# Window attention: another order of maxima, exponentials, copies and transposes on three engines

**Profile.** One profiled execution on the slowest core, in us unless ns is written; L12 is line 12 of the kernel. 1 busy time (PEld: TensorE's weight loads), 2 busy tenths in 40 slices (PEclk: granted clock), 3 DMA queues, 4 the chain that ended last, 5 costly groups with the idle time before them and its releaser, 6 DMA issues. The chain is left out here.

```text
span 1411.1 us, 38230 instructions
## 1 busy us (share of the span) xinstructions
PE 1362.4 (97%) x13900; PEld 1159.9 (82%) x13900; DVE 1073.2 (76%) x2349; ACT 920.4 (65%) x1874; POOL 802.5 (57%) x882
## 2 busy tenths in 40 slices
PE   6999999999998999999999999999999999989998
PEld 5788887898997888888899988887777878768886
DVE  6888897664547888895755669776999999978775
ACT  4666665565553556555655557786788888778775
POOL 3767766412104676663743437776666666637774
PEclk9999999999999999999999999999999999999999
DMA  6100000100001000000410010000000000000001
GB/s 218 50 3 1 0 2 2 38 1 0 1 1 61 2 3 0 1 2 2 126 40 16 0 43 1 1 0 2 2 2 0 0 0 0 1 1 16 31 30 46
DMA packets 21182, 26.36 MB, mean 19 GB/s; under 512 B 1985, under 2 KB 19137, under 8 KB 20929
## 3 DMA queue, kind: packets, MB, share of 16 engines
q1 hardware_dynamic: 20768, 24.61, 5.4%
q10 hardware_dynamic: 288, 0.07, 0.0%
HBM read 20.48 MB, written 4.19 MB: 17 GB/s over the span
## 5 line engine op out<-in xcount | busy, mean ns | idle before, releaser
L560 DVE TENSOR_TENSOR ffn_h_lo<-ffn_h,ffn_h_hi 128x512 fp32r<-128x512 f32 x112 | 87.6, 782 | 120.3 <-ACT ffn_h_hi L779 120.3
L778 ACT ACTIVATE ffn_h<-ffn_hp,c_b 128x512 f32<-128x512 f32 x112 | 77.2, 689 | 145.3 <-PE ffn_hp L881 144.8
L560 DVE TENSOR_TENSOR ternary_ffn_h_lo<-ternary_ffn_h,ternary_ffn_h_hi 128x512 fp32r<-128x512 f32 x128 | 105.6, 828 | 64.6 <-ACT ternary_ffn_h_hi L779 64.4
L1294 POOL TENSOR_TENSOR ret_qk<-ret_qk,ret_qk_sin 128x512 f32<-128x512 f32 x64 | 93.5, 1461 | 96.7 <-DVE ret_qk_sin L1401 96.7
L2292 POOL TENSOR_TENSOR win_rms<-win_sq_sum,win_minus_half 128x20 f32<-128x20 f32 x30 | 106.3, 3542 | 62.1 <-DVE win_sq_sum L2411 59.0
L894 PE MATMUL ternary_ffn_yp<-down_ternary,ternary_ffn_h_hi 128*128 128x256 f32 x512 | 130.7, 288 | 1.0 <-DVE ternary_ffn_h_lo L560 1.0
L894 PE MATMUL ternary_ffn_yp<-down_ternary,ternary_ffn_h_lo 128*128 128x256 f32 x512 | 127.5, 282 | 0.0
L894 PE MATMUL ffn_yp<-down_hi,ffn_h_hi 128*128 128x256 f32 x448 | 127.5, 284 | 0.0
L894 PE MATMUL ffn_yp<-down_hi,ffn_h_lo 128*128 128x256 f32 x448 | 125.0, 279 | 0.0
L894 PE MATMUL ffn_yp<-down_lo,ffn_h_hi 128*128 128x256 f32 x448 | 124.9, 279 | 0.0
L456 POOL TENSOR_TENSOR ternary_ffn_h_sq<-ternary_ffn_h_sq 128x512 f32<-128x512 f32 x61 | 92.2, 1519 | 30.9 <-ACT ternary_ffn_h_sq L788 27.1
(11 more groups left out here) (336 smaller groups left out, 4655.7 us busy)
## 6 DMA issues: line engine op xcount, KB each, us to landing
staging<-in_w SPq DMA_DIRECT2D x4, 1024.0 KB, 6.4
ffn_x_in<-in_x SPq DMA_DIRECT2D x8, 512.0 KB, 3.7
X<-in_x SPq DMA_DIRECT2D x7, 512.0 KB, 8.1
out<-X SPq DMA_DIRECT2D x7, 512.0 KB, 2.9
staging<-in_wqkv SPq DMA_DIRECT2D x2, 768.0 KB, 4.7
rotary<-in_rotary SPq DMA_DIRECT2D x1, 1024.0 KB, 7.2
staging<-in_w_up SPq DMA_DIRECT2D x1, 1024.0 KB, 5.2
staging<-in_w_down SPq DMA_DIRECT2D x1, 1024.0 KB, 7.7
```

The costliest lines, as they stand in the source:

```text
L560: nc.vector.tensor_tensor(h_lo[:, m % R, :], h[:, m % R, :], h_hi[:, m % R, :].bitcast(F32), ALU.subtract).then_inc(h_ready, 1)
L778: nc.scalar.activation(h[:, m % R, :], hp[m % 2][:, :], fn, bias=bias)
L1294: nc.gpsimd.tensor_tensor(whole_, whole_, qk_sin[:, r, :, :, :], ALU.add).then_inc(qk_done, 1)
```

**Old kernel.**

| what | value |
|---|---|
| median of three runs | 1413.55 us (1413.16 to 1413.99) |
| the profiled execution | 1412.88 us, span 1411.1 us |
| TensorE / VectorE / ScalarE / GpSimd busy over the span | 97% / 76% / 65% / 57% |
| the same in 1100 to 1130 us, inside the attention | 29.78 / 28.76 / 24.96 / 20.22 us of 30.00 |
| granted TensorE clock in that stretch | 1.00 |
| probability transposes `wa_tp` | first at 990.7, last at 1252.1 us |
| rotation on VectorE, one tile | products 0.48 and 0.55 us, sum 0.48 us |
| one group's maximum / statistics / copy of group 0 | 0.68 / 0.42 / 0.69 us |

**Computes.**

```python
def _L0_attn_b_ref(x, Wq, Wk, Wv, Wo, q_gain, pair_mix):
    H, KVH, HD, WINDOW = 16, 4, 16, 64
    q, k, v = heads(x @ Wq.T), heads(x @ Wk.T), heads(x @ Wv.T)
    q, k = rotary(rms_norm(q)), rotary(rms_norm(k))
    q = q * q_gain
    k_full, v_full = repeat(k, 4), repeat(v, 4)          # 16 query heads on 4 key heads
    mask = (pos[:, None] >= pos[None, :]) & (pos[:, None] - pos[None, :] < WINDOW)
    scores = where(mask, q @ k_full.T / 4.0, -inf)
    y = softmax(scores) @ v_full
    y = einsum('bpitd,poi->bpotd', pairs(y), pair_mix)
    return merge(y) @ Wo.T

x = x + _L0_attn_b_ref(_layernorm(x), ...)
```

**Change tried.** The instructions stay the same; their order on three engines changes. On VectorE the division comes ahead of the input's low part, the fourth maximum (group 2) directly behind the other three, the rotation ahead of group 0's copy, and the statistics behind that copy, next to their aggregate. On ScalarE the first exponential (group 0) comes ahead of the copy of group 3's transpose and of the output's high part, and the third exponential (group 1) ahead of `columns_out`. On TensorE the lowering of group 0 comes ahead of the transposes of group 3 and of the outputs, the transpose of group 0 ahead of the weighted sum, and the output product ahead of the next input's transposes.

```diff
 VectorE
+                    if live(n - 6, NT) and not final_tile(n - 5):
+                        divide(n - 6, k - 6)
                     if fresh(n - 2):
                         input_low(n - 2, k - 2)
-                    if live(n - 6, NT) and not final_tile(n - 5):
-                        divide(n - 6, k - 6)
...
                         row_max(n - 4, 3)
+                        row_max(n - 4, 2)
                     if fresh(n - 1):
                         normalise(n - 1, i, k, 1)
                     if live(n - 6, NT):
                         output_low(n - 6)
-                    if live(n - 4, NT):
-                        row_max(n - 4, 2)
...
-                    if fresh(n) and not at_start(n - 4):
-                        statistics(n, i, k)
+                    if live(n - 2, NT) and not made(n - 2, 2):
+                        rotate(n - 2, i, k, 2)
                     if live(n - 4, NT) and not final_tile(n - 4):
                         probs_copy(n - 4, 0)
-                    if at_start(n - 4):
+                    if fresh(n):
                         statistics(n, i, k)
-                    if live(n - 2, NT) and not made(n - 2, 2):
-                        rotate(n - 2, i, k, 2)
-                    if fresh(n):
                         aggregate(n, k)
 ScalarE
+                    first_, second, third, fourth = exponentials(n - 4)
+                    if live(n - 4, NT):
+                        exponential(n - 4, first_)
                     if live(n - 5, NT) and not final_tile(n - 5):
                         probs_out(n - 5, 3)
                     if live(n - 6, NT):
                         output_high(n - 6)
-                    first_, second, third, fourth = exponentials(n - 4)
-                    if live(n - 4, NT):
-                        exponential(n - 4, first_)
...
                         exponential(n - 4, second)
+                        exponential(n - 4, third)
                     if live(n - 5, NT):
                         columns_out(n - 5)
                     if live(n - 4, NT):
-                        exponential(n - 4, third)
                         exponential(n - 4, fourth)
 TensorE
+                    if here:
+                        lower(n - 4, 0)
                     if past:
                         transpose_probs(n - 5, 3)
                     if six:
                         transpose_outputs(n - 6)
-                    if here:
-                        lower(n - 4, 0)
...
                     if here:
                         lower(n - 4, 1)
+                    if here and not final_tile(n - 4):
+                        transpose_probs(n - 4, 0)
                     if past:
                         weighted(n - 5, k - 5)
...
-                    if here:
-                        transpose_probs(n - 4, 0)
+                    if six:
+                        out_product(n - 6)
                     if fresh(n - 1):
                         transposes(n - 1, k - 1)
-                    if six:
-                        out_product(n - 6)
                     if past:
                         transpose_back(n - 5)
```

**Outcome.** New time over old: 1.0051, so slower.

The changed kernel takes 1421.35 us (median of 4 runs, 1420.12 to 1421.62) beside 1413.77 us for the kernel before on the same chip: a ratio of 1.0051, 95% interval 1.0034 to 1.0069, or 7.6 us more.

What follows compares the result with a forecast made beforehand. The prediction took a loop through TensorE and ScalarE to bound the step, no engine being at its limit by itself. Saving 0.2 us over some 29 steady tiles, 5.8 us, took 1413.55 to about 1407.8; predicted 1408.0 us, range 1402.0 to 1413.5.

Steps and rivals of the forecast that it cites:

- VectorE isn't the limit: Steady window attention: VectorE was taken not to bound the step, so filling its wait by the fourth maximum was priced at nothing.
- the two waits on its own results: New VectorE self-waits, rotation on copy and aggregate on statistics: estimated 0.1 us each, paid for by VectorE's filled wait.
- idle time of 0.3 us a tile: VectorE's wait for the output's high part, 8.3 us in 28 tiles, to be filled by the fourth maximum.
- The loop that sets the step: Claimed loop of the 8.55 us tile: last exponential, next masks and scores, transposes, projection, ScalarE's squares, remaining exponentials.
- the masks' wait: TensorE waiting at the next tile's masks for this tile's last exponential: 4.5 us in 27 tiles.
- The lowering fills a gap behind the query transpose: On TensorE, group 0's lowering falls into about 0.2 us of idle time, bringing the projection about 0.2 us earlier.
- The strongest way to the other side: Group 0's copy behind the rotation delays the next transpose and masks by up to 0.2 us: about 1419 us.

**Why the prediction was wrong.**

The main cause of the loss is the new order of four pieces of work on VectorE, the block: rotation, copy of group 0's transpose, statistics, aggregate in place of statistics, copy, rotation, aggregate. With that block alone in the kernel before, the time is 1421.45 us, as with the whole change (1421.35); with the block put back and the rest of the change kept, it is 1409.95, 0.23% below the kernel before. The block puts the aggregate right behind the statistics and the rotation right behind the copy of its input, and VectorE waits there for its own results, in a stretch of the step where it had no time to spare. The step is the time from one tile's square sums on VectorE to the next tile's, 8.55 us before and 8.82 after; the stretch runs from the square sums to the padding, VectorE's last product before the keys and queries go to TensorE.

- *"VectorE isn't the limit", and the two waits on its own results cost nothing.* This is the step that failed. VectorE's stretch from the square sums to the padding grew by 0.40 us, from 5.06 to 5.46, and the way back from the padding to the next square sums gave back only 0.13. The prediction put each wait at an estimated 0.1 us and let the idle time of VectorE pay for both; no run shows that price, which was too low as well. In the means the rotation starts 0.19 us later behind the copy of the columns than the statistics did there, and with the aggregate moved behind the residual the stretch was 0.34 us shorter and the kernel took 1416.40 us. (The two add up to more than 0.40, as the copy of group 0 no longer waits 0.11 us for its transpose.) The prediction judged VectorE by its idle time of 0.3 us a tile, but that idle time stood in the other part of the step, between padding and square sums, where TensorE and ScalarE take as long as VectorE: in one tile before, the last maximum on VectorE and ScalarE's squares both end at 1109.65 us, and the square sums start at 1109.68. On the way from the square sums to the padding nothing was to spare in the kernel before: there VectorE and GpSimd, which makes the scales for the padding, take nearly the same time.
- *The loop that sets the step runs through the last exponential and the next masks.* Wrong loop. In the changed kernel the masks' wait fell from 4.5 to 1.0 us and the step grew from 8.55 to 8.82; with the block put back that wait was 4.9 us and the step 8.40. The loop runs through VectorE's padding, the key and query transposes, the projection, the squares, the square sums and back along VectorE to the padding: TensorE starts the key transpose 0.07 us behind the padding before and after.
- *The lowering fills a gap behind the query transpose, worth about 0.2 us a tile.* A gain of this kind is there without the block: with the block put back the step went to 8.40 us, 0.15 less than before. With the block in, the gap has closed by itself (3.37 us from padding to square sums with the block alone, 3.36 with the whole change), so the changed kernel got nothing of it.
- *The strongest way to the other side: the copy of group 0 comes late and holds the next transpose, 1419 us.* The time came near by luck, as this is only the second bound. The copy did start later, 1.95 us behind the square sums instead of 1.33, but in the changed kernel the padding comes last, 2.82 us after the copy's end, where TensorE, held by the copy alone, comes to the keys 2.64 us after it (measured with the aggregate apart). With the copy a little later still and no waits of VectorE on itself, the step was 8.74 us and the time 1420.20 us, and TensorE came to the keys after the padding was done. With the copy early and the aggregate right behind the statistics it was 9.03 us and 1426.05 us; there the copy also waited 0.31 us for the weighted sum of the tile before. In the changed kernel both paths are longer than before, and VectorE's own is the longer one.

Two independent waits don't have to be on the same path to spoil a change: mending the first, the aggregate, brought the step from 8.82 to 8.60 and no further, because the late copy then held TensorE. The rotation's wait was not taken out by itself, so its 0.19 us is read from the traces alone. How much of the 0.15 us gained by the rest of the change belongs to which of its moves, the lowering among them, was not tried.

**What to carry to other kernels.**

Before moving work on an engine that looks idle for part of a step, find where in the step the idle time stands, and follow the loop from one fixed instruction to its next instance across the engines: slack in one part of the loop paid for nothing in another here. Look also for a second engine that is nearly as late: in the kernel before GpSimd's scales are done only 0.14 us before VectorE's padding starts, so that a faster VectorE would soon wait for them. When instructions of one engine are reordered, keep something independent between a producer and its consumer, and check for each moved instruction which later one, on any engine, waits for it. A gap that one move is to fill may be closed already by the delay that another move brings; such parts don't add, so measure each alone.

**What the runs showed of the hardware.**

In these traces a VectorE instruction that reads the result of the one right before it starts later than one that doesn't. Behind statistics of 0.42 us the residual started 0.34 us after their start, overlapping their end; the aggregate that reads them started at 0.57, that is 0.15 us after their end. The trace shows the wait with VectorE as its own releaser, 3.5 us in 23 tiles, which is 0.15 each and less than the 0.23 us by which the start moved, because the lost overlap isn't counted as idle. The Trainium skill says in "Perfetto Trace Analysis", section "Optimizing Scalar/DVE Operations", of an instruction's profiled latency that "the write-acknowledgement half overlaps with the next instruction". The starts here agree in kind: the residual overlaps the end of the statistics, and the aggregate, which needs their result, doesn't.

Placement moved the time here, and not the number of instructions: with the same instructions, taking the one pair of statistics and aggregate apart moved the kernel from 1421.35 to 1416.40 us. The Trainium skill's "VectorE: DVE Perf Modes" advises, in "Rules for kernel authors", to minimise the number of chained operations and not the semaphores, and measures in "The DRAIN you can't avoid" that semaphores after each of eight copies cost nothing. In this kernel the measurement differs where the next instruction waits for the one right before it.

GpSimd's first instruction for the scales, over 128x20 elements, took 3.54 us, and its two instructions end 4.44 us after the start of VectorE's square sums. With group 0's copy moved later still, VectorE was idle ahead of the padding, which started 0.09 to 0.19 us behind them.
